# One program per engine for the routed experts and the last stage of a fused attention and mixture-of-experts block

## The chip, the cores and the metric

The kernel runs on one core of a Trainium2 chip. The metric is the time of one execution on the device in microseconds (us), taken as the median over several runs. The engines are TensorE (PE in the rows, its weight loads PEld), VectorE (DVE), ScalarE (ACT), GpSimd (POOL) and SyncE (SP), which issues most of the transfers.

## The reference

64 images are cut into 196 overlapping windows each, every window is multiplied by a weight matrix, and 32 text rows are appended, which gives 228 rows of 192 channels for an image. Then:

```
h = h + attention(layernorm(h))
h = h + ffn(layernorm(h))

def ffn(x):                                   # per row
    shared = square(relu(x @ w_fc_sh)) @ w_proj_sh
    scores = sigmoid(x @ router_w.T)          # 8 experts
    idx = top_k(scores + balance_bias, 2)
    tw = scores[idx] / (sum(scores[idx]) + 1e-20)
    routed = sum over the 2 of tw * (square(relu(x @ w1[e])) @ w2[e])
    return shared + routed
```

All of it is float32. Products marked high and low in the kernel split a float32 operand into a rounded part and a remainder, so that three fast products stand in for one exact one.

## The kernel before

Four stages run one after the other; each is a block of its own, in which every engine has one program, and between two blocks all engines wait for each other.

1. `embed_patches` (98 chunks of 128 windows) writes h to `seq_dram`. The text rows are loaded into `words` by GpSimd, normalised, and stored by GpSimd.
2. `attention_and_routing` (64 images) does attention, adds it to h (`h1`), stores h1, normalises it on GpSimd (`x2`), picks two experts for a row, and scatters the normalised row with an indirect transfer to a slot of its expert (`slots_dram`). A row of slots is 192 channels, a destination number and the first expert's number. SP also stores the whole `x2` with the two scores (`x_dram`, 196 columns).
3. `routed_experts` runs 122 tiles of 256 slots. Step t of TensorE's program transposes tile t+2 (`tp_x`), does the up product of tile t+1 (`hp_x`, 12 matmuls) and the down product of tile t (`yp_x`). ScalarE rounds the transposed tile (`xT_high_x`) and the weights (`w_high_x`) and takes relu; VectorE forms the remainders (`xT_low_x`, `w_low_x`), squares (`hT_x`), copies `yp_x` to `y_x`, and works out the destination (`dest`). GpSimd sends y to `y_rows_dram` with two indirect transfers for a tile.
4. `shared_expert_and_sum` runs 38 units of 384 rows: it loads x, h1, the two scores and the two routed rows of each row, does the shared expert (transpose `tp_c`, up `hp_c`, down `yp_c`), makes gates from the scores, and adds gate times routed row for both experts (six `hs_c` instructions of VectorE), then stores.

In stage 3 TensorE's program says which part of the next tile it waits for:

```
pe.wait_ge(w_parts, t + 2)
pe.wait_ge(x_parts, t + 2)
wait(pe, sq_done, t)
```

`w_parts` is counted up by VectorE's `w_low_x` (L1101), which comes in VectorE's program after `xT_low_x` (L1096) and `dest` (L1098) of the same tile; `xT_low_x` waits for ScalarE's `xT_high_x` (L1118). All engines but TensorE's weight loads take their instructions strictly in the order of the program.

Of the kernel before, what the change touches and what calls it, by code (L numbers as in the profile page):

```python
# [13 lines left out]
CH = 192  # L14
# [17 lines left out]
def embed_patches(nc, patches, w_tok, txt, seq, ident):  # L32
# [18 lines left out]
    with ExitStack() as ctx:  # L51
# [10 lines left out]
        words = sb("words", [m, n_txt, SEQ])  # L62
# [8 lines left out]
        zpad_set, rest_out, words_out, words_in, consts = sem("zpad_set"), sem("rest_out"), sem("words_out"), sem("words_in"), sem("consts_e")  # L71
# [25 lines left out]
        def _(sp):  # L97
# [33 lines left out]
            sp.wait_ge(words_out, 32)  # L131
# [19 lines left out]
        def _(dve):  # L151
# [33 lines left out]
            def text():  # L185
                dve.wait_ge(words_in, 32)
                spread(TXT_AT + 1, words, *all_)
# [5 lines left out]
        def _(pool):  # L193
# [5 lines left out]

            def load_text():  # L200
                for gg in range(2):
                    pool.dma_start(words[B * gg:B * gg + B, :, 0:CH], txt.rearrange("b (u g) c -> g b u c", g=2)[gg, :, :, :]).then_inc(words_in, 16)
# [15 lines left out]
            def chunk(k, i):  # L218
                if isinstance(k, int) and k == 2 and i == 0:
                    load_text()  # L220
                if not isinstance(k, int) or k * RING + i >= 2:
                    rows(k, i - 2)
            def text():
                finish(TXT_AT + 1, words, *all_)
                pool.wait_ge(row_ready, TXT_AT + 1)
                for gg in range(2):
                    pool.dma_start(seq[:, 128 * gg + 126 - n_txt:128 * gg + 126, :], words[B * gg:B * gg + B, :, :]).then_inc(words_out, 16)
# [5 lines left out]
        def _(act):  # L233
            def chunk(k, i):
# [3 lines left out]
                if isinstance(k, int) and k == i == 0:  # L238
                    round_w(1)

# [12 lines left out]
def attention_and_routing(nc, seq, w_qkv, w_proj, b_proj, router_t, bias,  # L253
                          h1_out, x2_out, slots, tile_i, texp, ident):
# [19 lines left out]
    with ExitStack() as ctx:  # L274
# [10 lines left out]
        stats2, mv2 = sb("stats2", [128, 2, 6]), sb("mv2", [128, 2, 2])  # L285
        vare2, rstd2 = sb("vare2", [128, 2]), sb("rstd2", [128, 2])
# [15 lines left out]
        h1 = [sb(f"h1_{i}", [128, 2, CH]) for i in range(2)]  # L302
# [18 lines left out]
        empty = sb("empty", [128, 2 * E, SLOTS // 128, ROW])  # L321
# [37 lines left out]
        x2_st = [sem(f"x2_st{i}") for i in range(4)]  # L359
# [40 lines left out]
        def _(sp):  # L400
# [9 lines left out]
            def step(k, c):  # L410
                s = 4 * k + c
                if is_image(k, c - 1):
                    sp.wait_ge(h1_ready, s)
# [6 lines left out]
                if is_image(k, c - 3):  # L420
                    sp.wait_ge(x2_ready, s - 2)
                    sp.wait_ge(weight_ready, s - 2)
                    store(x2_out[s - 3, :, :], x2[(c - 3) % 4], x2_st[(c - 3) % 4])
# [21 lines left out]
            for i in range(4):  # L445
                sp.wait_ge(x2_st[i], 48 * (B // 4))

        @block.gpsimd
        def _(pool):
# [43 lines left out]
            def rsqrt(b, mv_, var_, rstd_, got, done):  # L493
# [3 lines left out]
                pool.tensor_tensor(rstd_[:, :], var_[:, :], mhalf[:, :], ALU.pow).then_inc(done, 1)  # L497

            def step(k, c):
                s = 4 * k + c  # L500
                if s in (2, 3):
                    half = slice(E * (s - 2), E * (s - 1))
                    pool.memset(empty[:, half, :, 0:CH], 0.0)
                    pool.memset(empty[:, half, :, CH + 1], -1.0)
                    pool.iota(empty[:, half, :, CH], pattern=[[SLOTS, E], [1, SLOTS // 128]], base=2 * T + E * (s - 2) * SLOTS,
                              channel_multiplier=SLOTS // 128, allow_small_or_imprecise_dtypes=True).then_inc(empty_set, 1)
                if is_image(k, c - 1):
                    i = (c - 1) % 4
                    rsqrt(s - 1, mv2, vare2, rstd2, ln2_mv, ln2_rstd)
                    wait(pool, x2_st[i], 48 * (k + (c - 1) // 4))  # L510
# [3 lines left out]
                    for t in range(2):  # L514
                        pool.tensor_scalar(x2[i][:, t, 0:CH], h1[(c - 1) % 2][:, t, :], mv2[:, t, 0:1], rstd2[:, t:t + 1],  # L515
# [7 lines left out]
                if is_image(k, c - 4):  # L523
                    i = c % 4
                    pool.wait_ge(x2_ready, s - 3)
                    pool.wait_ge(pos_ready, s - 3)
                    pool.sem_inc(begun, 1)
                    for n in range(2):
                        for t in range(J):
                            pool.indirect_dma_start(slots, bass.IndirectOffsetOnAxis(ap=posi[i % 2][:, n, t:t + 1], axis=0),  # L530
                                                    x2[i][:, t, 0:ROW], None).then_inc(sent[i], 16)
# [230 lines left out]
        def _(dve):  # L762
# [112 lines left out]
            def step(k, c):  # L875
# [29 lines left out]
                def spread(stats_, mv_, of, got, done, b):  # L905
                    for t in range(2):
                        last = dve.bn_stats(stats_[:, t, :], of[:, t, :])
# [3 lines left out]
                    for t in range(2):  # L911
                        last = dve.bn_aggr(mv_[:, t, :], stats_[:, t, :])
# [470 lines left out]
```

## Time and profile before

| | |
|---|---|
| median of 3 runs | 1797.67 us (1795.46 to 1802.51) |
| profiled execution, own time | 1801.75 us |
| its span (first to last instruction) | 1800.1 us |
| PE, PEld, DVE, ACT, POOL busy | 92%, 86%, 78%, 57%, 54% |
| HBM read, written | 194.46 MB, 99.16 MB |

Stages by the trace: embedding to 375 us, attention 383 to 1179 us, routed experts 1186 to 1585 us, last stage 1588 to 1800 us. The busy shares are averages over stages with different limits, so each stage is read by itself. A busy TensorE is not one at its peak, since its matmuls overlap in the records.

### The profile page before, as it was taken

The page shows a single profiled execution, that of the slowest core. Times are in us where ns is not written, and L with a number is a line of the kernel's source. Part 1 is how long each engine was busy: PE and PEld are TensorE (multiplying, and loading weights), DVE is VectorE, ACT ScalarE, POOL GpSimd, SP SyncE. Part 2 cuts the span into 40 slices and gives each one's busy share as a digit, 9 for nine tenths or more (in the row PEclk, how much of TensorE's full clock was granted, in tenths as well). Part 3 has the DMA queues.
Part 4 walks back from the last instruction along what each step waited for, and adds up shares of the span by engine and source line. Part 5 has one row for each costly group of instructions (what it writes and reads, how often), then busy time and mean ns, then how long its engine had stood idle before and what let it go on. Part 6 is the DMA issues. An engine that isn't in the chain of part 4 may idle for free. (4 is left out here: it accounts for less than half of the span.)

```text
span 1800.1 us, 52108 instructions
## 1 busy us (share of the span) xinstructions
PE 1652.7 (92%) x17620; PEld 1539.8 (86%) x17620; DVE 1409.7 (78%) x4208; ACT 1024.2 (57%) x1941; POOL 976.0 (54%) x1295
## 2 busy tenths in 40 slices
PE   6899999969999999999999999559999999969998
PEld 5889999958888888888888888459999999958887
DVE  4677888847888888888888888648888888838888
ACT  3343444437777777777777777224555455525554
POOL 2566877733566555565565565636566666621110
PEclk9999999989999999999999999679999999969999
DMA  7877777611333222222222222257777777759996
GB/s 193 251 266 239 275 248 250 229 49 38 90 100 94 83 83 85 82 83 84 82 84 84 83 84 78 91 154 218 218 219 219 219 218 218 210 177 285 300 290 222
DMA packets 168433, 295.91 MB, mean 164 GB/s; under 512 B 39661, under 2 KB 118938, under 8 KB 168140
## 3 DMA queue, kind: packets, MB, share of 16 engines
q1 hardware_dynamic: 134636, 217.90, 40.8%
q0 software_dynamic: 27584, 63.82, 11.2%
q10 hardware_dynamic: 6048, 12.00, 1.8%
q8 instruction: 102, 1.67, 0.4%
q14 instruction: 63, 0.52, 0.1%
HBM read 194.46 MB, written 99.16 MB: 163 GB/s over the span
## 5 line engine op out<-in xcount | busy, mean ns | idle before, releaser
L143 PE MATMUL emb_ps<-w_tok_parts,pat_high 121*128 121x384 f32 x1176 | 342.6, 364 | 29.8 <-DVE pat_low L175 29.8
L1016 POOL DMA_INDIRECT y_rows_dram<-y_x,dest_i x244 | 234.9, 963 | 170.2 <-DVE y_x L1087 129.5
L530 POOL DMA_INDIRECT slots_dram<-x,posi x256 | 255.1, 996 | 131.1 <-issue 131.1
L145 PE MATMUL emb_ps<-w_tok_parts,pat_low 121*128 121x192 f32 x1176 | 296.7, 252 | 0.0
L237 ACT ACTIVATE pat_high<-pat 121x1536 fp32r<-121x1536 f32 x98 | 146.0, 1489 | 202.5 <-DMA pat<-patches 192.9
L143 PEld LDWEIGHTS emb_ps<-w_tok_parts,pat_high 121*128 121x128 f32 x1176 | 224.0, 190 | 33.5 <-issue 20.3
L145 PEld LDWEIGHTS emb_ps<-w_tok_parts,pat_low 121*128 121x128 f32 x1176 | 227.7, 194 | 0.0
L175 DVE TENSOR_TENSOR pat_low<-pat,pat_high 121x1536 fp32r<-121x1536 f32 x98 | 172.3, 1759 | 35.3 <-ACT pat_high L237 32.8
L1076 PE MATMUL yp_x<-w_x,hT_x 96*128 96x192 f32 x976 | 178.8, 326 | 0.1
L207 POOL TENSOR_TENSOR vare_one<-mv_one,eps 128x1 f32<-128x1 f32 x98 | 121.6, 1241 | 100.1 <-DVE mv_one L169 100.1
L1118 ACT ACTIVATE xT_high_x<-tp_x 96x512 fp32r<-96x512 f32 x122 | 72.5, 594 | 167.7 <-PE tp_x L1057 167.7
L1076 PEld LDWEIGHTS yp_x<-w_x,hT_x 96*128 96x128 f32 x976 | 156.9, 190 | 0.4 <-issue 0.4
L1067 PE MATMUL hp_x<-xT_high_x,w_high_x 96*96 96x256 f32 x488 | 147.9, 303 | 0.0
L515 POOL TENSOR_SCALAR x<-h,mv,rstd 128x192 f32<-128x192 f32 x128 | 128.8, 1007 | 20.9 <-POOL rstd L497 18.8
L1067 PE MATMUL hp_x<-xT_low_x,w_high_x 96*96 96x256 f32 x488 | 137.9, 282 | 0.0
L1067 PE MATMUL hp_x<-xT_high_x,w_low_x 96*96 96x256 f32 x488 | 137.5, 282 | 0.0
L1096 DVE TENSOR_TENSOR xT_low_x<-tp_x,xT_high_x 96x512 fp32r<-96x512 f32 x122 | 83.8, 687 | 67.6 <-ACT xT_high_x L1118 67.6
L692 ACT ACTIVATE pT<-py 128x512 f32<-128x512 f32 (+1 forms) x128 | 103.9, 812 | 55.0 <-PE py L562 55.0
L884 DVE TENSOR_REDUCE rowmax<-sc 128x8 f32<-128x504 f32 (+1 forms) x128 | 120.5, 942 | 16.9 <-PE sc L663 16.0
L697 ACT ACTIVATE prob<-prob 128x504 f32<-128x504 f32 (+1 forms) x128 | 106.7, 834 | 39.1 <-DVE prob L889 37.8
L576 PE MATMUL py<-vbd,pT 128*64 128x34 f32 x3072 | 115.1, 227 | 8.4 <-ACT pT L692 2.6
L889 DVE TENSOR_TENSOR prob<-sc,rowmax 128x504 f32<-128x504 f32 (+1 forms) x128 | 120.4, 941 | 2.3
(223 smaller groups left out, 4616.5 us busy)
## 6 DMA issues: line engine op xcount, KB each, us to landing
pat<-patches SPq DMA_DIRECT2D x98, 726.0 KB
w_x<-w_experts SPq DMA_DIRECT2D x122, 288.0 KB
x_x<-slots_dram SPq DMA_DIRECT2D x122, 194.0 KB
y_c<-y_rows_dram SPq DMA_DIRECT2D x38, 576.0 KB, 6.7
h_sb<-seq_dram SPq DMA_DIRECT2D x64, 194.0 KB, 2.5
x_c<-x_dram POOLq DMA_DIRECT2D x38, 288.0 KB, 6.0
hs_c<-h_dram SPq DMA_DIRECT2D x38, 288.0 KB, 4.4
out_dram<-hs_c ACTq DMA_DIRECT2D x38, 288.0 KB, 4.0
```

The source lines that it names most:

```text
L143: pe.matmul(ps[i][:, :, :].rearrange("p a c -> p (a c)"), high[i][:, t, :], w_parts[:, t, :, :].rearrange("p a c -> p (a c)"), start=(t == ...
L145: last = pe.matmul(ps[i][:, 0, :], low[i][:, t, :], w_parts[:, t, 0, :], start=False, stop=(t == kt - 1))
L175: dve.tensor_tensor(low[i][:, :, :], pat[i][:, :, :], high[i][:, :, :], ALU.subtract).then_inc(low_ready, 1)
L207: pool.tensor_tensor(vare[:, :], mv[:, :, 1], eps[:, 0:n], ALU.add).then_inc(ln_chain, 1)
L237: act.activation(high[i][:, :, :], pat[i][:, :, :], ACT.Copy).then_inc(high_ready, 1)
L515: pool.tensor_scalar(x2[i][:, t, 0:CH], h1[(c - 1) % 2][:, t, :], mv2[:, t, 0:1], rstd2[:, t:t + 1], ALU.subtract, ALU.mult)
L530: pool.indirect_dma_start(slots, bass.IndirectOffsetOnAxis(ap=posi[i % 2][:, n, t:t + 1], axis=0), x2[i][:, t, 0:ROW], None).then_inc(sent ...
L884: dve.tensor_reduce(rmax[n][:, :, :], scores_of(n), AXX, ALU.max).then_inc(rmax_ready, 1)
L889: dve.tensor_tensor(prob[n][:, :, :, 0:KEYS], scores_of(n), rmax[n][:, :, :].rearrange("p r (h o) -> p r h o", o=1) .to_broadcast([128, (R ...
L1016: pool.indirect_dma_start(y_rows, bass.IndirectOffsetOnAxis(ap=dest_i[c % R][:, n:n + 1], axis=0), y[c % R][:, n, :], None).then_inc(y_st[ ...
L1067: last = pe.matmul(hp[i][0:KC, m, :], wp[i][:, cc, m * KC:(m + 1) * KC], xp[i][:, cc, :], start=(cc == n == 0), stop=(cc == 1 and n == 2))
L1076: last = pe.matmul(yp[c % 2][:, n, 0:CH], hT[c % 2][:, cc, n * 128:(n + 1) * 128], w[c % R][:, 1, cc, :], start=(cc == 0), stop=(cc == 1))
```

## The change

- **Slots and gates.** A row of slots carries the two scores as well (196 columns instead of 194), and GpSimd's sends wait for the scores. `x2` is no longer stored. Mean and reciprocal deviation are written next to h1 and stored with it (194 columns instead of 192).
- **Routed experts.** Six buffers instead of four. VectorE works out the gate of each slot; the copy of `yp` moves to ScalarE, which scales it by the gate, one instruction for each of the two halves.
- **Last stage.** x is formed on GpSimd from h1's rows with the stored mean and deviation. The channels are split 128+64 instead of 96+96, and the 64 channels' high and low parts are stacked into 128 rows of one operand, so that the up product takes 10 matmuls instead of 12. The routed rows come already scaled: VectorE adds both and h1 with two instructions, and the shared expert with a third.
- **One block.** Stages 3 and 4 are one block with shared PSUM banks; each engine goes straight on. h1's first four units are loaded while stage 3 ends; x of unit 0 is formed before the last send. The loads of y wait until all sends have landed.
- **Text.** The text is loaded by ScalarE's queue as long rows (16 text rows to a partition), ScalarE copies it into `words`, and GpSimd stores it with four transfers of 776-byte pieces.

```
 def routed_experts
-    R, I = 4, SLOTS // 128
+    R, I = 6, SLOTS // 128
...
     on_vector, step:
-        if is_tile(k, c - 1): take(k, c - 1)      # dest_i, y <- yp
         dve.tensor_tensor(xT_low[i][:, :, :], tp[i][0:KC, :, :], xT_high[i][:, :, :], ALU.subtract).then_inc(x_parts, 1)
-        dve.scalar_tensor_tensor(dest[(c + 2) % R][:, :], x[(c + 2) % R][:, :, CH + 1], texp[:, bass.ds(t + 2, 1)],
-                                 x[(c + 2) % R][:, :, CH], ALU.not_equal, ALU.add).then_inc(dest_ready, 1)
+        for to, column, first, second in ((dest_i[r], CH, ALU.not_equal, ALU.add), (gate_1, ROW, ALU.is_equal, ALU.mult),
+                                          (gate_2, ROW + 1, ALU.not_equal, ALU.mult)):
+            dve.scalar_tensor_tensor(to[:, :], x[r][:, :, CH + 1], of, x[r][:, :, column], first, second)
+        dve.scalar_tensor_tensor(gate_sum[:, :], x[r][:, :, ROW], 1e-20, x[r][:, :, ROW + 1], ALU.add, ALU.add).then_inc(gate_parts, 1)
+        dve.wait_ge(gate_parts, 2 * t + 5)
+        dve.tensor_tensor(gate_1[:, :], gate_1[:, :], gate_2[:, :], ALU.add)
+        dve.reciprocal(gate_sum[:, :], gate_sum[:, :]).then_inc(gate_parts, 1)
+        dve.wait_ge(gate_parts, 2 * t + 6)
+        dve.tensor_tensor(gate[r][:, :], gate_1[:, :], gate_sum[:, :], ALU.mult).then_inc(dest_ready, 1)
         dve.wait_ge(w_high_done, t + 3)
         dve.tensor_tensor(w_low[i][:, :, :], w[(c + 2) % R][:, 0, :, :], w_high[i][:, :, :], ALU.subtract)\
            .then_inc(w_parts, 1)
...
     on_scalar:
+    def take(k, c):
+        act.wait_ge(dn_mm, R * k + c + 1)
+        act.wait_ge(dest_ready, R * k + c + 1)
+        wait(act, y_st[c % R], 16 * I * (k + c // R))
+        for n in range(I):
+            last = act.activation(y[c % R][:, n, :], yp[c % 2][:, n, 0:CH], ACT.Copy, scale=gate[c % R][:, n:n + 1])
+        last.then_inc(y_ev, 1)
...
 def shared_expert_and_sum
     on_sync:
+        def load_h(k, c):
+            wait(sp, routed_added, 2 * u - 6)
+            sp.dma_start(hs[i][:, :, :], rows_of(h1_rows, u)).then_inc(hs_in[i], 16)
+        def step(k, c):
+            if not isinstance(k, int) or u >= 4:
+                load_h(k, c)
+            wait(sp, summed, u - 3)
+            sp.dma_start(y[i][:, :, :, :], ...)
+        for c in range(4):
+            load_h(0, c)
+        y_stored(sp)
...
     on_gpsimd:
+            for j in range(J):
+                last = pool.tensor_scalar(x[c % 2][:, j, :], hs[i][:, j, 0:CH], hs[i][:, j, CH:CH + 1], hs[i][:, j, CH + 1:SEQ],
+                                          ALU.subtract, ALU.mult)
...
     on_vector:
+        dve.tensor_tensor(y[i][:, :, 0, :], y[i][:, :, 0, :], y[i][:, :, 1, :], ALU.add).then_inc(routed_added, 1)
+        dve.tensor_tensor(y[i][:, :, 0, :], y[i][:, :, 0, :], hs[i][:, :, 0:CH], ALU.add).then_inc(routed_added, 1)
+        dve.tensor_tensor(res[i][:, :, :], yp[c % 2][:, 0:J, 0:CH], y[i][:, :, 0, :], ALU.add).then_inc(summed, 1)
...
 def experts
+        @block.gpsimd
+        def _(pool):
+            routed_gpsimd(pool, lambda: shared_gpsimd(pool, True))
+            shared_gpsimd(pool, False)
```

VectorE's program in the loop over routed tiles, one step before the change (dest: destination, y_x: the tile's result):

```order
L1086 CAST dest_i<-dest 128x2 [waits y_st2,dn_mm_x]
L1087 COPY y_x<-yp_x 128x384
L1095 REGISTER_ALU
L1096 TENSOR_TENSOR xT_low_x<-tp_x,xT_high_x 96x512 [waits x_high_x]
L1098 ISA [waits y_ev]
L1098 SCALAR_TENSOR_TENSOR dest<-x_x,texp 128x2
L1101 TENSOR_TENSOR w_low_x<-w_x,w_high_x 96x384 [waits w_high_done]
L1107 TENSOR_TENSOR hT_x<-relu_x,hp_x 96x512 [waits dn_mm_x,relu_ev_x]
```

The same step of VectorE after it (banks: the shared PSUM banks):

```order
L1078 TENSOR_TENSOR xT_low_x<-banks,xT_high_x 96x512 [waits x_high_x]
L1084 ISA [waits dest_ready,y_st1]
L1084 SCALAR_TENSOR_TENSOR dest_i<-x_x,texp 128x2
L1084 SCALAR_TENSOR_TENSOR gate<-x_x,texp 128x2 x2
L1085 SCALAR_TENSOR_TENSOR gate_sum<-x_x 128x2
L1086 ISA
L1087 TENSOR_TENSOR gate<-gate 128x2 [waits gate_parts]
L1088 RECIPROCAL gate_sum<-gate_sum 128x2
L1089 REGISTER_ALU
L1090 TENSOR_TENSOR gate<-gate,gate_sum 128x2 [waits gate_parts]
L1092 TENSOR_TENSOR w_low_x<-w_x,w_high_x 96x384 [waits w_high_done]
L1098 TENSOR_TENSOR hT_x<-relu_x,banks 96x512 [waits dn_mm_x,relu_ev_x]
```

The copy and the cast are gone from the front of the step, and seven small instructions stand between `xT_low_x` and `w_low_x`, where one stood. ScalarE's step before and after:

```order
L1118 ACTIVATE xT_high_x<-tp_x 96x512 [waits up_mm_x,x_tr_x]
L1120 ACTIVATE w_high_x<-w_x 96x384 [waits w_in_x0]
L1124 ACTIVATE relu_x<-hp_x 96x512 [waits sq_done_x,up_mm_x]
```

```order
L1107 ACTIVATE y_x<-banks,gate 128x192 [waits dest_ready,dn_mm_x]
L1107 ACTIVATE y_x<-banks,gate 128x192
L1117 ACTIVATE xT_high_x<-banks 96x512 [waits up_mm_x,x_tr_x]
L1119 ACTIVATE w_high_x<-w_x 96x384 [waits w_in_x0]
L1123 ACTIVATE relu_x<-banks 96x512 [waits sq_done_x,up_mm_x]
```

The two scaled copies of the previous tile's result now stand ahead of `xT_high_x`. Last, TensorE's up product of a unit in the last stage after the change (before: 12 matmuls of 96x384):

```order
L1297 MATMUL banks<-xT_high_c,w_high_c 128x384 [waits sq_a_c,x_high_c]
L1297 MATMUL banks<-xT_high_c,w_low_c 128x384
L1297 MATMUL banks<-xT_low_c,w_high_c 128x384 [waits x_parts_c]
L1297 MATMUL banks<-xT_high_c,w_high_c 128x384 [waits x_parts_c]
L1297 MATMUL banks<-xT_high_c,w_low_c 128x384
L1297 MATMUL banks<-xT_high_c,w_high_c 64x384 [waits relu_b_ev_c]
L1297 MATMUL banks<-xT_high_c,w_low_c 64x384
L1297 MATMUL banks<-xT_low_c,w_high_c 64x384
L1297 MATMUL banks<-xT_high_c,w_high_c 64x384
L1297 MATMUL banks<-xT_high_c,w_low_c 64x384
```

It has two groups of five, the second with 64 output rows.

## Rows read from the trace of the kernel before

**Rows 1.** Windows: stretch: length, PE, PEld, DVE, ACT, POOL busy (instructions), clock, DMA share, GB/s.
```profile
450.00:1130.00 680.00, 647.76 (x10136) 573.97 (x10135) 576.29 (x2251) 521.13 (x1156) 408.96 (x522) 1.00 0.30 85
1210.00:1570.00 360.00, 360.00 (x2736) 356.01 (x2735) 293.18 (x684) 182.21 (x343) 219.56 (x228) 1.00 0.77 218
1616.00:1780.00 164.00, 161.32 (x982) 145.49 (x981) 138.39 (x363) 85.19 (x164) 22.48 (x30) 1.00 0.92 291
```

**Rows 2.** Timeline of one routed tile: start, us, engine, line, instruction.
```profile
1404.70 0.60 PE L1057 MATMUL tp_x<-ident,x_x 128*96 128x128 f32 x4
...
1405.05 0.36 PE L1067 MATMUL hp_x<-xT_high_x,w_high_x 96*96 96x256 f32 x1
...
1405.41 0.59 ACT L1118 ACTIVATE xT_high_x<-tp_x 96x512 fp32r<-96x512 f32 x1 [1.23 <-PE tp_x L1057]
...
1405.91 0.51 ACT L1120 ACTIVATE w_high_x<-w_x 96x384 fp32r<-96x384 f32 x1
...
1406.04 0.69 DVE L1096 TENSOR_TENSOR xT_low_x<-tp_x,xT_high_x 96x512 fp32r<-96x512 f32 x1 [0.42 <-ACT xT_high_x L1118]
...
1406.65 0.21 DVE L1098 SCALAR_TENSOR_TENSOR dest<-x_x,texp 128x2 f32<-128x2 f32 x1
1406.78 0.55 DVE L1101 TENSOR_TENSOR w_low_x<-w_x,w_high_x 96x384 fp32r<-96x384 f32 x1
...
1407.86 0.60 PE L1057 MATMUL tp_x<-ident,x_x 128*96 128x128 f32 x4
1408.06 0.16 DVE L1086 CAST dest_i<-dest 128x2 int32<-128x2 f32 x1
```

**Rows 3.** Groups of ScalarE by form: instruction, count, busy us, mean ns, idle before.
```profile
L713 ACT ACTIVATE kbd<-px,head_mask 128x512 f32<-128x512 f32 x128 | 80.0, 675 | 3.5 <-PE px L546 3.5
...
L728 ACT ACTIVATE xn<-h_sb 128x192 f32<-128x192 f32 x128 | 62.2, 533 | 23.5 <-DMA h_sb<-seq_dram 23.5
...
L748 ACT ACTIVATE x_high<-px 128x512 fp32r<-128x512 f32 x64 | 37.9, 591 | 0.8 <-PE px L633 0.8
```

**Rows 4.** Timeline of VectorE in the last stage.
```profile
1701.58 0.15 DVE L1221 SCALAR_TENSOR_TENSOR total_c<-wt_c 128x3 f32<-128x3 f32 x1
1701.76 0.18 DVE L1223 RECIPROCAL total_c<-total_c 128x3 f32<-128x3 f32 x1
1701.97 0.17 DVE L1225 TENSOR_TENSOR wt_c<-wt_c,total_c 128x6 f32<-128x6 f32 x1
1702.05 0.76 DVE L1229 TENSOR_TENSOR hs_c<-yp_c,hs_c 128x576 f32<-128x576 f32 x1
```

**Rows 5.** The chain that ended last: start, us, what.
```profile
1589.25 3.63 DMA x_c<-x_dram
...
1596.48 4.13 PE hp_c L1265 x12
...
1621.12 2.35 PE hp_c L1265 x12
...
1786.69 2.26 PE hp_c L1265 x12
```

**Rows 6.** Timeline where the routed stage ends.
```profile
1576.76 3.15 PE L1076 MATMUL yp_x<-w_x,hT_x 96*128 96x192 f32 x16
...
1583.53 0.96 POOL L1016 DMA_INDIRECT y_rows_dram<-y_x,dest_i  x1 [0.30 <-issue]
```

**Rows 7.** Groups by form on GpSimd and VectorE.
```profile
L515 POOL TENSOR_SCALAR x<-h,mv,rstd 128x192 f32<-128x192 f32 x128 | 128.8, 1007 | 20.9 <-POOL rstd L497 18.8 <-DMA slots_dram<-x,posi 2.0
L207 POOL TENSOR_TENSOR vare_one<-mv_one,eps 128x1 f32<-128x1 f32 x98 | 121.6, 1241 | 100.1 <-DVE mv_one L169 100.1
...
L831 DVE TENSOR_TENSOR prod<-pick,sig 128x32 f32<-128x32 f32 x64 | 19.6, 306 | 0.0
```

**Rows 8.** Transfers of the page: count, KB each, median us to landing.
```profile
hs_c<-h_dram SPq DMA_DIRECT2D x38, 288.0 KB, 4.4
```

**Rows 9.** Waits between 80 and 140 us: us in total, times, longest.
```profile
PE emb_ps L143 <- DVE pat_low L175: 9.0, 4, 3.3
```

## What the change should do, predicted blind

> **What bounds the kernel now.** I read the windows first, one for each stage. TensorE is busy 648 of 680 us in attention, all of 360 us in the routed stage, and 161 of 164 us in the last stage, each at the full granted clock [rows 1]. The reader is to see that every stage is set by TensorE's own instructions, so that work taken off another engine is worth nothing by itself, and work given to one costs only if TensorE comes to wait for it. The timeline of one routed tile gives the period there: 1407.86 - 1404.70 = 3.16 us [rows 2]. The chain that ended last gives the period of the last stage: from unit 4 (1621.12) to unit 37 (1786.69) there are 33 periods, 5.02 us each [rows 5]. The same chain shows what the boundary between the two stages costs: TensorE ends its routed work at 1576.76 + 3.15 = 1579.9 us [rows 6], and its unit 0 starts at 1596.48, in which twelve matmuls take 4.13 us instead of 2.35, the sign of the lower granted clock [rows 5].
>
> I make the sum against the profiled execution, 1801.75 us (span 1800.1 and 1.65 around it). The median of the runs lies 4.1 us lower, at 1797.67, and I take that off at the end.
>
> **Attention: 0.** The stored x2 goes (128 larger and 64 small transfers), which SP issues and nobody on TensorE waits for, at a DMA share of 0.30 [rows 1]. h1 is now stored after GpSimd's deviation instead of after h1 itself, a few us later in a period of about 12 us (680 us for some 58 images), and its buffer is asked for again two images on. If that cover were gone, it would cost its lateness for each image, but I see no row that comes near.
>
> **Text: 0, between -5 and +4.** Four waits of TensorE for `pat_low`, together 9.0 us, fall between 80 and 140 us, where the text is loaded and normalised [rows 9]. The load's part may shrink with the long rows. But the store now has the short pieces, ScalarE has a copy of 3072 elements more, and the text's bytes are the same. The bounds are half of the 9 us given back, and as much again lost.
>
> **Boundary: -10.** Now the transpose of unit 0 starts when GpSimd has formed x(0): after the send before the last one, near 1582, three instructions of 1.0 us [rows 7] take it to 1585.3. Transpose, rounding and the first matmul follow 1.6 us later, so unit 0 starts at about 1587 instead of 1596.5. Then it stalls again: the last send starts behind x(0), so it ends 3 us later than the 1584.5 of [rows 6], at 1587.7; it lands near 1590, the loads of y are issued then and land some 5 us later (h rows need 4.4 us [rows 8]). VectorE's two adds hold up its square of unit 1, so unit 2 starts at about 1598, and unit 4 at 1607.1 if the clock is full. It is 1621.12 now: a gain of 14. But TensorE is still idle for more than 5 us, and after the 13 us now the first four units took 24.6 us (1596.48 to 1621.12) instead of 4 x 5.02 = 20.1 [rows 5]. I count 4 us for that again, which leaves 10. Bounds: 3 (the clock low for longer, and the loads of y later) and 14.
>
> **Last stage, steady: -7.** Ten matmuls take the place of twelve. Twelve take 2.26 to 2.35 us [rows 5], so two are 0.38, and TensorE alone would run 5.02 - 0.38 = 4.64 us a unit, which gives 33 x 0.38 = 12.5 us. VectorE has three 384-column instructions (by the 512 columns of 0.69 and the 384 of 0.55 in [rows 2], 0.5 each) and three of 576 columns (0.76, [rows 4]), together 3.8 us: it fits, as do GpSimd's 3.0. But h's rows have become the start of a long chain. The load of h for unit u stands in SP's queue behind the load of y of unit u-1, which waits for the sum of unit u-5. From there: 0.5 to issue, 5 to land (4.4 in [rows 8], with a y load ahead of it), x 3.0 to 4.5, transpose and wait for its turn on TensorE 2.9, and 11.3 from the unit's first matmul to its sum (a period, relu, square, remainders, two adds, the sum, in VectorE's order). That is 22.7 to 24.2 us in five periods, 4.54 to 4.84. I take 4.8: 33 x 0.22 = 7 us. Bounds: 12.5, and 0 for a chain of 25.1.
>
> **GpSimd beside VectorE.** The two adds of VectorE have both operands in SBUF, and GpSimd now computes beside them. The trace shows who loses: a GpSimd addition on 128x1 elements takes 1241 ns on average where it falls beside `pat_low`, more than 192 columns take in attention (1007), while VectorE's `prod`, beside GpSimd's x, takes 306 ns where small instructions take 150 to 180 [rows 4, 7]. So VectorE loses 0.15 at most, GpSimd what VectorE uses (0.7 to 1.5 us a unit, in the 4.5 above). The Trainium skill's page SBUF — State Buffer (section Who interferes with whom) says that whichever of the two starts first holds the shared ports for its whole instruction and the other fully blocks. The trace agrees where VectorE is first; by that rule VectorE would also wait for GpSimd's whole instruction, which is the fourth rival below.
>
> **Tail: -4.** From the first matmul of the last unit to the end of the span it is now 1800.1 - 1786.69 = 13.4 us [rows 5]. After: 1.9 up, 4.1 for two down products, 0.8 for one sum, 2.6 for the store, 9.4. Six instructions and the three on the gates are gone from behind the last product.
>
> **Routed experts: +12.** This is the disputed term. VectorE gives up the cast and the copy and takes six more small instructions, ScalarE takes two more; both still fit in 3.16 us (ScalarE 1.7 + 0.7, VectorE about 2.7). What changes is the time from a tile's transpose (S = 1404.70) to its `w_low_x`, for which the up product of the next step waits. Now [rows 2]: ScalarE starts at S + 0.71, VectorE at 1.34, `w_low_x` at 2.08, and it ends at 2.63. It is needed at 3.16 + 0.35 = 3.51: a slack of 0.9 us. After:
> - The two scaled copies start when the down product is done, S + 0.20 (the cast now, 1408.06 - 1407.86). A copy with a scale from SBUF takes 675 ns where a plain one takes 591, so 84 for the pointer; xn, with two pointers and 192 columns, takes 533, so one pointer 449 [rows 3]. They overlap by 0.09 (1405.41 + 0.59 against 1405.91), and PSUM as a source may save a little: 0.34 each. ScalarE's rounding starts at 0.20 + 0.68 = 0.88.
> - VectorE starts 0.63 later, 1.51. The first small instruction starts 0.61 after that, the two others with `texp` and the sum 0.13 apart (0.39), then as in [rows 4] 0.18, 0.08, 0.21 and 0.08 with their waits: 1.55 in place of 0.74. `w_low_x` starts at 3.06, ends at 3.61, and TensorE starts 0.1 later, 3.71.
>
> That is 0.20 too late. A late up product moves its own step and only the next transpose, so two periods grow by the excess: 3.71 + 2.81 (up and down product, 1407.86 - 1405.05) = 6.52 for two, 3.26 for one, +0.10. With some 117 steady periods it is +12. Lower bound 0: the copies hide ahead of 0.71, small instructions at 0.08 each, 3.3 in all. Upper bound: copies of 0.53 without overlap, each small instruction its full 0.15 to 0.21: 4.6 in all, a period of 3.7, +66. I take the middle of the nearest rows, since every piece has a like one among them. ScalarE's work on the path is also in the Trainium skill's page ScalarE: Activation LUTs (section What ACT_TABLE_LOAD costs): 186 ns and 0.833 a column, 93 for each pointer, 93 of overlap. It would make the copies 0.35 each, as an estimate, and the term +13.
>
> **Sum.** 0 + 0 - 10 - 7 - 4 + 12 = -9: 1792.7 for the profiled execution, 1788.7 for the median; I say 1789.
>
> **Rivals.**
> - The routed stage keeps 3.16 us, because `w_low_x` comes before 3.51: 1777. The slack of 0.9 speaks for it, the sum of 1.0 against it; it needs 0.2 us less than I count.
> - The routed stage slows much more: with `w_low_x` ready at 4.2 the period is 3.5, +40 instead of +12, 1817. It needs the copies at their 0.53 and the waits of ScalarE and VectorE not hidden. The others give 21 us back, so from 4.03 on the kernel is slower than before by over 0.5%.
> - The last stage gains little: the chain over h's rows holds 5.0 us a unit, or the clock stays low for as long as now. With half of each it is 1797, with all of both 1803. The 4.54 to 4.84 above speak against the first, the long idle for the second.
> - VectorE blocks for GpSimd's whole instruction at both adds: 3.8 + 2 = 5.8 us a unit, +33 against 4.8, 1822. `prod` speaks against it.
>
> **Chances.** Forecast 0.40 (its own range 1780 to 1797), the first rival 0.24, the second 0.13, the third 0.19, the fourth 0.04. About 0.5%, 9 us, is what a measurement of this kernel can tell from no change: the bounds are 1788.7 and 1806.7. The forecast lies on the lower one, so a little over half of it counts as faster (0.22), with 0.23 of the first rival and 0.02 of the third: 0.47. Slower are the second and fourth and a little of the third: 0.19. The rest, 0.34, is the same. A range of 1771 to 1812 leaves out the low end of the first rival and most of the second and fourth.
>
> **What would show it.** In the routed stage: a period of 3.26, TensorE waiting for `w_low_x` ahead of the up product, at 0.2 us in two periods; none of it in the first rival's case. At the boundary: unit 0 at 1587 plus the 12 us of the routed stage, and a wait for y before unit 2. In the last stage: 4.8 us between units, TensorE waiting for the transpose's x. In attention the same period. The prediction is wrong if the period of the routed stage lies outside 3.16 to 3.4, if a unit takes over 5 us, or if the embedding stage changes by more than 5 us.

## The result: 0.8% faster, near the forecast, in part by other terms than forecast

The changed kernel takes 1786.63 us in the median (15 runs, 1775.37 to 1811.08), the kernel before beside it 1801.01 us (15 runs). The ratio is 0.9918, with a 95% interval of 0.9895 to 0.9941. The forecast was 1789.0. It was worked out from a median of 1797.67 us before, so it stood for a gain of 8.7 us (a ratio of 0.9952); the gain measured is 14.4 us, more than that and outside of it by the interval. The profiled execution has a span of 1789.2 us against 1800.1. Ratios leave out a kernel's executions that took over 1.5% more than its fastest (one of these 15; below, three of the eight with y on ScalarE's queue, 1804 to 1829 us), and the profiles of that kernel and of the one with the second store are of such executions, 32 and 24 us over their medians, most of it in the embedding, which ended at 416 and 405 us, so that their later stages are read as those of the others.

The windows of the changed kernel, in the columns of [rows 1]:

```profile
450.00:1130.00 680.00, 657.86 (x10220) 582.87 (x10219) 585.23 (x2286) 527.47 (x1171) 413.97 (x525) 1.00 0.24 71
1200.00:1570.00 370.00, 370.00 (x2769) 358.00 (x2768) 301.20 (x1155) 254.72 (x576) 262.01 (x231) 1.00 0.77 216
1615.00:1780.00 165.00, 148.74 (x908) 135.14 (x907) 126.80 (x196) 71.25 (x130) 102.72 (x96) 0.98 0.73 229
```

In attention TensorE runs 10220 matmuls in 680 us, where it ran 10136. In the last stage it is busy for 149 of 165 us, where it was busy for 161 of 164: it has less to do and waits for others. Laid end to end, the stages account for the 10.9 us between the two spans (us; bounded by the starts of the first and last matmul named):

| | before | after | difference | forecast |
|---|---|---|---|---|
| start to last embedding product | 373.7 | 381.1 | +7.4 | 0 |
| first to last score product, attention | 739.3 | 730.7 | -8.6 | 0 |
| between the stages around attention | 79.8 | 77.9 | -1.9 | 0 |
| first up product to last down product, routed | 386.8 | 394.1 | +7.3 | +12 |
| last down product to unit 4 | 41.5 | 27.0 | -14.5 | -10 |
| unit 4 to unit 37 | 165.5 | 169.1 | +3.6 | -7 |
| unit 37 to the end | 13.5 | 9.3 | -4.2 | -4 |

The same routed tile in the timeline of the changed kernel, beside [rows 2]:

```profile
1402.59 0.60 PE L1048 MATMUL banks<-ident,x_x 128*96 128x128 f32 x4
...
1402.79 0.73 ACT L1107 ACTIVATE y_x<-banks,gate 128x192 f32<-128x192 f32 x2 [0.71 <-PE banks L1067]
...
1403.41 0.59 ACT L1117 ACTIVATE xT_high_x<-banks 96x512 fp32r<-96x512 f32 x1
...
1404.03 0.69 DVE L1078 TENSOR_TENSOR xT_low_x<-banks,xT_high_x 96x512 fp32r<-96x512 f32 x1 [0.62 <-ACT xT_high_x L1117]
...
1404.64 0.21 DVE L1084 SCALAR_TENSOR_TENSOR dest_i<-x_x,texp 128x2 int32<-128x2 f32 x1
1404.77 0.34 DVE L1084 SCALAR_TENSOR_TENSOR gate<-x_x,texp 128x2 f32<-128x2 f32 x2
...
1405.57 0.55 DVE L1092 TENSOR_TENSOR w_low_x<-w_x,w_high_x 96x384 fp32r<-96x384 f32 x1
...
1405.73 0.60 PE L1048 MATMUL banks<-ident,x_x 128*96 128x128 f32 x4
1406.17 0.36 PE L1058 MATMUL banks<-xT_high_x,w_high_x 96*96 96x256 f32 x1
```

`w_low_x` ends at 1406.12, 3.53 us behind the transpose, and the up product starts 0.44 us behind the next transpose, where it was 0.35. This is the forecast's chain, with its pieces a little shorter. The mean period is 3.210 us, from transposes at 1209.95 to 1569.51; before it was 3.160.

The chain that ended last shows the new bound of the last stage (start, us, what):

```profile
1591.90 3.69 PE banks L1297 x10
...
1605.64 4.46 DMA hs_c<-h_dram
...
1610.64 3.19 POOL x_c L1222 x3
...
1624.58 6.88 DMA hs_c<-h_dram
...
1736.18 5.29 DMA hs_c<-h_dram
...
1742.73 2.01 POOL x_c L1222 x2
...
1749.44 0.76 DVE res_c L1251
1750.21 0.33 SPq L1206
1750.58 5.23 DMA hs_c<-h_dram
1756.04 3.42 POOL x_c L1222 x3
```

From one load of h's rows to the next that it leads to, 1736.18 to 1750.58, are 14.4 us and three units; the eight such turns from 1647.30 to 1765.40 take 14.4 to 15.3 us, 14.76 in the mean. The load itself takes 4.5 to 6.9 us, and the slow one is followed by a gap of 2.09 us on TensorE:

```profile
1635.34 0.54 PE L1281 MATMUL banks<-ident,x_c 128*128 128x128 f32 x3 [2.09 <-POOL x_c L1222]
```

That unit took 8.1 us, as the granted clock fell with it (0.57 between 1636 and 1640 us), and the last but one, behind a load of 6.5 us, 9.2. The other units come in turns of 5.7, 4.7 and 4.3 us, 4.9 in the mean.

At the boundary TensorE waits 5.31 us for GpSimd's x(0):

```profile
1586.25 2.99 POOL L1222 TENSOR_SCALAR x_c<-hs_c 128x192 f32<-128x192 f32 x3
1589.39 0.88 PE L1281 MATMUL banks<-ident,x_c 128*128 128x128 f32 x3 [5.31 <-POOL x_c L1222]
```

### The profile page after: what moved, and what is told of

The parts are those of the page before. It is cut to its first block and busy times, and to the rows that moved or that the text cites. A ratio compares the mean times of both kernels' runs of the same rounds, so it can differ in the third digit from the quotient of the medians.

```text
span 1789.2 us, 52301 instructions
## 1 busy us (share of the span) xinstructions
PE 1646.6 (92%) x17544; PEld 1525.8 (85%) x17544; DVE 1403.7 (78%) x4510; ACT 1085.5 (61%) x2149; POOL 1111.2 (62%) x1373
## 5 line engine op out<-in xcount | busy, mean ns | idle before, releaser
L1010 POOL DMA_INDIRECT y_rows_dram<-y_x,dest_i x244 | 276.3, 1132 | 136.4 <-issue 105.6
L1067 PE MATMUL banks<-w_x,hT_x 96*128 96x192 f32 x976 | 178.8, 326 | 0.1
L1222 POOL TENSOR_SCALAR x_c<-hs_c 128x192 f32<-128x192 f32 x114 | 121.7, 1078 | 65.2 <-DMA hs_c<-h_dram 60.4
L1067 PEld LDWEIGHTS banks<-w_x,hT_x 96*128 96x128 f32 x976 | 156.8, 190 | 0.4 <-issue 0.4
L1058 PE MATMUL banks<-xT_high_x,w_high_x 96*96 96x256 f32 x488 | 147.6, 303 | 0.9 <-DVE w_low_x L1092 0.9
L1078 DVE TENSOR_TENSOR xT_low_x<-banks,xT_high_x 96x512 fp32r<-96x512 f32 x122 | 83.8, 687 | 81.2 <-ACT xT_high_x L1117 80.6
L1107 ACT ACTIVATE y_x<-banks,gate 128x192 f32<-128x192 f32 x244 | 89.2, 416 | 89.9 <-PE banks L1067 89.9
L512 POOL TENSOR_SCALAR x<-h 128x192 f32<-128x192 f32 x128 | 130.2, 1018 | 15.0 <-issue 11.4
L1058 PE MATMUL banks<-xT_high_x,w_low_x 96*96 96x256 f32 x488 | 137.9, 283 | 0.0
L1058 PE MATMUL banks<-xT_low_x,w_high_x 96*96 96x256 f32 x488 | 137.7, 282 | 0.0
```

The lines of the kernel that those rows point to most:

```text
L512: pool.tensor_scalar(x2[i][:, t, 0:CH], h1_i[:, t, 0:CH], h1_i[:, t, CH:CH + 1], h1_i[:, t, CH + 1:SEQ], ALU.subtract, ALU.mult)
L1010: pool.indirect_dma_start(y_rows, bass.IndirectOffsetOnAxis(ap=dest_i[c % R][:, n:n + 1], axis=0), y[c % R][:, n, :], None).then_inc(y_st[ ...
L1058: last = pe.matmul(hp[i][0:KC, m, :], wp[i][:, cc, m * KC:(m + 1) * KC], xp[i][:, cc, :], start=(cc == n == 0), stop=(cc == 1 and n == 2))
L1067: last = pe.matmul(yp[c % 2][:, n, 0:CH], hT[c % 2][:, cc, n * 128:(n + 1) * 128], w[c % R][:, 1, cc, :], start=(cc == 0), stop=(cc == 1))
L1222: last = pool.tensor_scalar(x[c % 2][:, j, :], hs[i][:, j, 0:CH], hs[i][:, j, CH:CH + 1], hs[i][:, j, CH + 1:SEQ], ALU.subtract, ALU.mult)
```

## The experiments

Each kernel was timed in five rounds beside the kernel before, and its ratio is against that. The stretches named are those of the table above, read from each kernel's profile.

### Attention: what gave 8.6 us?

In the kernel before, VectorE's search for the row maximum (`rowmax`) starts late. The timeline of VectorE and GpSimd, kernel before:

```profile
710.86 1.09 POOL L530 DMA_INDIRECT slots_dram<-x,posi  x1 [1.14 <-issue]
...
711.25 0.42 DVE L899 TENSOR_TENSOR o<-py,rden 128x256 f32<-128x256 f32 x1
...
711.98 0.68 DVE L884 TENSOR_REDUCE rowmax<-sc 128x8 f32<-128x504 f32 x1 [0.31 <-PE sc L663]
```

and of the changed kernel:

```profile
714.95 1.09 POOL L528 DMA_INDIRECT slots_dram<-x,posi  x1 [1.29 <-DVE posi L871]
...
715.23 0.42 DVE L897 TENSOR_TENSOR o<-py,rden 128x256 f32<-128x256 f32 x1
...
715.73 0.68 DVE L882 TENSOR_REDUCE rowmax<-sc 128x8 f32<-128x504 f32 x1
```

Before, `rowmax` starts when GpSimd's send has ended (710.86 + 1.09 = 711.95), 0.31 us behind `o`; after, it starts in the middle of the send. The page puts the wait down to TensorE's scores, though they end 0.14 us ahead of `o` in both. My first theory (A) was that the added wait on GpSimd shifts the send out of the way. Two kernels test it. The changed one without the wait:

```
-                    pool.wait_ge(weight_ready, s - 3)
                     pool.wait_ge(x2_ready, s - 3)
```

> The changed kernel without GpSimd's wait for the scores ahead of its first send (the wait for the positions behind it already covers the scores). Nothing else is changed; x2 is still not stored. Theory A (the port): in the kernel before, VectorE's search for the row maximum started in 44 of 55 images only when GpSimd's first indirect send had ended, 0.33 us late; the additional wait moved that send 0.1 us back, so that the search now starts ahead of whatever blocks it. Then this kernel shows the 0.33 us again in most images, attention takes about 739 us from first to last score product instead of 731, and the time rises by 8 us. Theory B (the traffic): attention became shorter because x2 is no longer stored and h1 is stored later. Then attention stays at 731 us and the time stays the same.

Attention took 730.3 us, the kernel 1785.45 us (0.9909, 0.9876 to 0.9942). The second is the kernel before with the same wait added:

> The kernel before with one wait more on GpSimd, for the scores, ahead of its first send; x2 is still stored. Theory A (the port): the 0.33 us ahead of the row maximum goes, attention takes 731 us instead of 739, the time falls by about 8 us. Theory B (the traffic): attention stays at 739 us, the time is unchanged.

Attention took 743.6 us and the kernel 1810.03 us (1.0052, 1.0024 to 1.0081): slower. Theory A fell on both sides. Its send starts about 0.1 us later, and `rowmax` waited 0.38 us instead of 0.33 (medians), again until the send's end. Two more kernels took the next candidates. The first has the line added in SyncE's step, behind a wait for the scores, with `h1_st` counted to match:

```
+                if is_image(k, c - 2):
+                    if not isinstance(k, int) or s >= 3:
+                        sp.wait_ge(weight_ready, s - 2)
+                    store(x2_out[s - 2, :, :], h1[(c - 2) % 2], h1_st[(c - 2) % 2])
```

> The changed kernel with a second store of h1 into a tensor that nobody reads, with three transfers for an image, issued by SyncE when the scores are ready. It stands for the stores of x2 that the change removed (the same number, 1% fewer bytes, the same queue, about the same time in the period). Theory B (the traffic of the removed stores costs attention its 8.5 us): first to last score product takes 739 us again instead of 731, and the wait of 0.33 us ahead of the row maximum comes back. Theory C (the form of GpSimd's send, or where things lie in SBUF): it stays at 731 us.

The other is the kernel before with whole rows of slots, and with GpSimd's wait for the scores:

```
-                                                    x2[i][:, t, 0:ROW], None).then_inc(sent[i], 16)
+                                                    x2[i][:, t, :], None).then_inc(sent[i], 16)
```

> The kernel before with rows of slots of 196 columns in place of 194, sent whole, and with the wait for the scores; x2 is still stored, the gates are still applied in the last stage. Theory C (GpSimd's send of part of a row holds VectorE's row maximum back until it has ended): attention takes 731 us instead of the 739 to 744 of the kernels with short rows, the wait ahead of the row maximum is gone. Theory B (the stores of x2): 739 to 744 us, the wait is there in most images.

With the second store attention took 751.9 us (1810.89 us, ratio 1.0035), with whole rows but x2 stored 742.4 us (1813.14 us, 1.0044). The stores are left, and the direct test is the kernel before without them. Its last stage loads h1's rows in place of x2's, so it leaves out the part of that stage that depends on x2:

```
-                    store(x2_out[s - 3, :, :], x2[(c - 3) % 4], x2_st[(c - 3) % 4])
...
-                    wait(pool, x2_st[i], 48 * (k + (c - 1) // 4))
```

> The kernel before without the stores of x2 and GpSimd's wait for them. The last stage reads h1's rows in place of x2's, and two columns of h1 in place of the scores, so that the part of the computation that depends on x2 is left out. Rows of slots are still 194 columns. Theory B (the stores of x2 cost attention its 8.5 us): first to last score product takes 730 to 731 us, as in every version of the changed kernel without a second store, and no wait is seen ahead of the row maximum; the time falls by about 9 us. Theory D (the later store of h1, or bn_aggr's new target, or where things lie in SBUF, makes the difference): 739 us or more.

Attention took 729.8 us, the kernel 1795.51 us (0.9944, 0.9911 to 0.9977). The waits of VectorE between 520 and 1100 us (us in total, times, longest) show where the time was. Kernel before:

```profile
DVE h L930 <- PE pw L591: 27.2, 49, 0.6
DVE rowmax L884 <- PE sc L663: 13.2, 40, 0.5
```

Kernel before with whole rows of slots:

```profile
DVE h L932 <- PE pw L593: 27.2, 49, 0.6
DVE rowmax L886 <- PE sc L665: 16.6, 46, 0.4
```

Kernel before without the stores of x2:

```profile
DVE h L923 <- PE pw L584: 27.7, 50, 0.6
DVE rden L888 <- PE py L569: 11.8, 50, 0.2
```

TensorE's waits in the same stretch show how it reaches the engine that sets the stage, in the kernel before:

```profile
PE pw L590 <- DVE oT L923: 10.9, 38, 0.3
PE pw L671 <- DVE o L899: 6.8, 27, 0.4
PE pw L671 <- issue: 4.5, 23, 0.2
```

and without the stores of x2, in full:

```profile
PE pw L664 <- DVE o L892: 11.5, 50, 0.5
```

The wait for `o` is the same in both. The wait for `oT`, which VectorE makes behind `rowmax`, is there with the stores only: 10.9 us in the 580 us looked at.

The row for `rowmax` is there whenever SyncE stores a second tensor for each image, and in none of the ten profiles without one, where attention took 729.8 to 730.7 us. In the second store's kernel it stands at 18.3 us, with 4.5 us more of VectorE waiting for that store itself, so its 751.9 us is more than the price of the removed stores (its ratio says the same: 1.0035 against 0.9918 is 21 us). That the stores cost the time is shown. How they hold `rowmax` back is not, and GpSimd's send need not be part of it. Between 450 and 1100 us 40 of the 44 late starts in the kernel before lie within 0.06 us of the end of a send, but in the kernel with the second store only 4 of 31 do; and in the kernel before most of them lie 0.32 to 0.34 us behind the end of SyncE's last issue, as closely.

### Routed experts

The seven small instructions go behind `w_low`:

```
                 .then_inc(x_parts, 1)
+                dve.wait_ge(w_high_done, t + 3)
+                dve.tensor_tensor(w_low[i][:, :, :], ...).then_inc(w_parts, 1)
                 r, of = (c + 2) % R, texp[:, bass.ds(t + 2, 1)]
...
                 dve.tensor_tensor(gate[r][:, :], gate_1[:, :], gate_sum[:, :], ALU.mult).then_inc(dest_ready, 1)
-                dve.wait_ge(w_high_done, t + 3)
-                dve.tensor_tensor(w_low[i][:, :, :], ...).then_inc(w_parts, 1)
```

> The changed kernel with VectorE's seven small instructions for destination and gate moved behind w_low, ahead of the square. Theory A (they hold back w_low, for which TensorE waits): w_low ends about 2.65 us after the transpose instead of 3.53, the period is 3.16 us again or a little less, the routed stage takes 383 us instead of 391, and the time falls by 7 us. Theory B (the period of 3.22 us comes from something else, say ScalarE's two scaled copies, or TensorE's own instructions): the stage keeps 389 to 391 us.

It takes 1778.5 us (0.9843, 0.9809 to 0.9877). First to last up product is 382.4 us, where the changed kernel has 391.0, and the period is 3.147 us. Its timeline:

```profile
1402.55 0.60 PE L1048 MATMUL banks<-ident,x_x 128*96 128x128 f32 x4
...
1403.99 0.69 DVE L1078 TENSOR_TENSOR xT_low_x<-banks,xT_high_x 96x512 fp32r<-96x512 f32 x1 [0.45 <-ACT xT_high_x L1117]
...
1404.60 0.54 DVE L1080 TENSOR_TENSOR w_low_x<-w_x,w_high_x 96x384 fp32r<-96x384 f32 x1
...
1405.70 0.60 PE L1048 MATMUL banks<-ident,x_x 128*96 128x128 f32 x4
```

`w_low_x` ends 2.59 us behind the transpose, and the next transpose comes after 3.15 us. The scaled copies are still in it and cost nothing.

### The last stage

ScalarE issues the load of y for unit u + 2 behind its store of unit u - 2, whose buffer it takes; SyncE keeps the loads of h and the first four of y:

```
     on_sync, step:
-            wait(sp, summed, u - 3)
-            sp.dma_start(y[i][:, :, :, :], ...)
...
     on_scalar, step:
                 store(k, c - 2)
+                if not isinstance(k, int) or u + 2 < units:
+                    load_y(act, k, c + 2)
```

> The changed kernel with the loads of the routed rows y issued by ScalarE behind its store of the unit whose buffer they take, so that SyncE's loads of h's rows stand behind no wait for a sum. Theory A (the long chain over h's rows sets the last stage): TensorE's gap of 1.1 us in every third unit goes, a unit takes 4.6 to 4.7 us instead of 4.9, and the stage is 7 to 10 us shorter. Theory B (GpSimd's x beside VectorE's adds, or VectorE itself, sets the pace): it stays at 4.9 us a unit.

It takes 1772.46 us (0.9803, 0.9769 to 0.9836). From unit 4 to unit 37 are 144.8 us, 4.39 a unit, less than the 4.6 to 4.7 expected: the 4.64 that I held for TensorE's own time was too high.

### The boundary

GpSimd forms x(0) in step 119, ahead of the sends of tiles 118 to 121:

```
+            if isinstance(k, int) and R * k + c == NT - 3:
+                between()
             if is_tile(k, c - 1):
                 send(k, c - 1)
         steps(pool, step)
-        between()
```

> The changed kernel with x of unit 0 formed on GpSimd three tiles earlier, ahead of the send of tile 118, in place of behind the send of tile 120. Theory A (TensorE's 5.3 us of idle time behind the last down product are the wait for x(0), and the loads of y start late because x(0) stands ahead of the last send): unit 0's up product starts about 2.5 us after the last down product ends instead of 7.8, the loads of y are issued 3 us earlier, and unit 4 starts 3 to 5 us earlier, which is also the gain. Theory B (the loads of y set the boundary, and what is gained ahead of them is lost while VectorE waits for them): unit 4 starts less than 2 us earlier.

It takes 1791.18 us (0.9939, 0.9912 to 0.9966). Unit 0 starts 2.9 us behind the start of the last down product instead of 8.1, but unit 4 after 27.3 us against 27.0, as theory B had it. The windows from the last down product to unit 4 show why. The changed kernel:

```profile
1584.00:1611.00 27.00, 19.66 (x108) 16.71 (x108) 14.06 (x24) 11.20 (x21) 20.01 (x20) 0.87 0.48 163
```

x(0) early:

```profile
1593.00:1620.00 27.00, 21.93 (x106) 18.13 (x106) 13.75 (x24) 11.21 (x21) 17.11 (x17) 0.75 0.48 166
```

TensorE shows more busy time for 2 matmuls fewer, since they last longer: the granted clock was 0.75 in the mean instead of 0.87. GpSimd, with x(0) ahead, had four tiles to send: its last send ended 5.8 us behind the down product (8.0 in the changed kernel), y(0) was added at 12.5 (14.5), and x(1) and y kept TensorE dry in units 0 and 1, which took 8.4 and 7.3 us. What started early ran out early, at a lower granted clock.

### The text, and the edits together

The text part as before, in the changed kernel:

```
-                    for half in range(2):
-                        act.dma_start(flat_text[...], txt[...]).then_inc(words_in, 16)
-                    act.activation(words[:, :, 0:CH], flat_text[:, :, :], ACT.Copy).then_inc(words_set, 1)
+                    for gg in range(2):
+                        pool.dma_start(words[B * gg:B * gg + B, :, 0:CH], txt.rearrange("b (u g) c -> g b u c", g=2)[gg, :, :, :])...
...
+                    pool.dma_start(seq[:, 128 * gg + 126 - n_txt:128 * gg + 126, :], words[B * gg:B * gg + B, :, :])...
```

> The changed kernel with the text part as before: loaded by GpSimd in 768-byte pieces straight into words, no copy on ScalarE, stored with two transfers of 12 KB pieces. Theory A (the new text part costs the embedding stage its 7 us): the last row sum of the embedding is at 374 to 376 us instead of 381 to 385, and TensorE's gap of 6.3 us near 80 us is 3.3 again. Theory B (the stage's end varies by that much from run to run whatever the text part does): it stays at 381 to 385 us, or one profile can't tell.

It took the embedding to 376.7 us, the kernel to 1788.06 us (0.9929, 0.9896 to 0.9962): no gain in time over the changed kernel. Both successful edits together:

> The changed kernel with both edits that each helped: the small instructions for the gates behind w_low, and the loads of y issued by ScalarE. Theory A (they bear on different stages and add up): the routed stage takes 382 to 383 us from its first to its last up product, a unit of the last stage 4.39 us, and the time is 8 us + 18 us below the changed kernel, about 1760 us. Theory B (what TensorE gains in one stage it gives back through the lower clock or the transfers): above 1770 us.

It takes 1759.62 us (0.9742, 0.9694 to 0.9790), 1.8% below the changed kernel: routed 381.9 us, 4.38 us a unit. Its windows:

```profile
1200.00:1570.00 370.00, 370.00 (x2824) 365.78 (x2823) 307.88 (x1173) 259.98 (x589) 223.14 (x233) 1.00 0.77 222
...
1612.00:1750.00 138.00, 137.70 (x883) 129.54 (x882) 119.91 (x190) 68.61 (x126) 98.36 (x96) 1.00 0.86 270
```

TensorE is busy for 137.7 of 138 us. Now it sets the last stage: a busy share alone would not show that, as the kernel before had 161 of 164 us (see below), but the gaps for x are gone and a unit takes 4.38 to 4.41 us in all four kernels with this edit. The same with the old text part, made with the same edit as above:

> The kernel with both edits, and the text part as before. It stands beside the one with the new text part on the same chip. Theory A (the new text costs 5 us, the difference of the embedding's ends in the profiles so far, 379 on average against 384): 5 us faster than its neighbour. Theory B (the stage's end wanders by more than the text is worth): the intervals of the two overlap nearly wholly.

1760.82 us (0.9749, 0.9705 to 0.9793): the same. The embedding ended at 374.4 us in its profile, and at 386.4 in its neighbour's. In all, it ended between 373.7 and 382.8 us with the old text part (six profiles) and between 381.1 and 399.0 with the new one (six; the two others, 405 and 416, are those named above). The profiles speak for a cost of the new text, the times of two pairs don't show one. It stays open.

Last, x(0) early once more, with VectorE's first adds moved behind the square of unit 1:

```
+            if isinstance(k, int) and u == 0:
+                return
+            if isinstance(k, int) and u == 1:
+                add_routed(0, 0)
+                add_shared(0, 0)
+                add_routed(0, 1)
+                return
             add_routed(k, c)
```

> The kernel with both edits, with x of unit 0 formed three tiles earlier, and with VectorE's first adds (which wait for y) moved from step 0 into step 1, so that TensorE has unit 2 to work on while y lands. Theory A (x early alone gained nothing since VectorE waited for y in step 0 and TensorE ran dry at the lower clock): unit 4 starts about 21 us behind the end of the last down product in place of 27 to 28, and the time is 5 us below its neighbour. Theory B (TensorE still runs dry, as all that it can do ahead of y is 3 units): less than 2 us.

1763.1 us (0.9748, 0.9702 to 0.9794), no gain: unit 4 starts 30.3 us behind the start of the last down product. TensorE waited 3.47 us for GpSimd's x(1), which stands behind four tiles' sends:

```profile
1601.80 0.90 PE L1291 MATMUL banks<-ident,x_c 128*128 128x128 f32 x3 [3.47 <-POOL x_c L1226]
```

The window of the boundary, with the granted clock at 0.77:

```profile
1592.00:1622.00 30.00, 22.33 (x107) 17.39 (x106) 13.67 (x25) 11.19 (x21) 18.52 (x20) 0.77 0.48 164
```

## Why the forecast held, and which of its steps did not

- **The total** fits by luck in part. It is -10.9 against -9 in the profiled execution, where two terms that I counted at nothing were +7.4 and -8.6 and cancelled, and three others missed by 4.5 to 10.6 us with both signs. By the medians it is -14.4 against -8.7, and 1786.63 lies so near 1789 because the kernel before also came out higher, at 1801.01 instead of 1797.67. The mechanisms of the second half are those that I named. A total that fits shows little by itself.
- **Attention, 0: wrong.** The step that failed is "nobody on TensorE waits for" the stores. Nobody waited for them by name, but 13.2 us of VectorE's waits ahead of `rowmax`, and behind them 10.9 us of TensorE's for `oT`, came and went with them. I took the price of a transfer to be its wait, and none was named.
- **Text, 0: open.** The embedding changed by more than the 5 us that I had named as the limit. That was my own condition for a wrong prediction, and it was met; but its end varies by 9 us between profiles with the old text part and by 18 us with the new one.
- **Routed, +12: the mechanism was right, the size was not.** It measured +7.3, and 3.21 us for 3.26. The pieces: rounding at 0.82 (forecast 0.88), remainder at 1.44 (1.51), `w_low_x` ended at 3.53 (3.61), the up product at 3.58 (3.71). By the forecast's own formula 3.58 + 2.81 = 6.39 gives 3.20. For a scaled copy I had 0.34 from rows, and 0.35 as an estimate from the Trainium skill's page ScalarE: Activation LUTs (section What ACT_TABLE_LOAD costs). The profile doesn't tell the two apart, as the rounding started 0.06 to 0.08 us sooner than with either. My upper bound was summed wrongly by 2 us: 3.7 us for 117 periods are +64, not +66. The first rival (3.16 kept) missed by little: the up product started 0.44 us behind the next transpose instead of 0.35.
- **Boundary, -10: right in kind.** Unit 0 starts at 8.1 us behind the start of the last down product, y is issued at 9.4. It gave 14.5, since the 4 us that I took off for the low clock were not lost: the first four units took 18.9 us, where they had taken 24.6.
- **Steady, -7: the loop was named rightly, its size was not.** The step that failed is the term 33 x 0.22. The loop closes over three units and not over the five that I had: in VectorE's order the sum of unit u - 2 stands behind the remainders of unit u, and lets SyncE go on to h of unit u + 3. Its mean is 14.76 us, 4.92 a unit where I took 4.8, so that in two profiles without a late unit (the old text, and the gates late) the 33 units take 162.7 us, 2.8 less than before. Here two late units, for which the term had no room, turned it into +3.6. The 4.64 beside it, for TensorE alone, failed too, because it took 5.02 as TensorE's own time. With the loop cut TensorE needs 4.39. In the kernel before its up product stood behind VectorE's remainder, and the records, whose ends are modelled, covered most of the wait:

```profile
1700.70 0.95 DVE L1209 TENSOR_TENSOR xT_low_c<-tp_c,xT_high_c 96x768 fp32r<-96x768 f32 x1 [0.64 <-ACT xT_high_c L1293]
1701.79 0.41 PE L1265 MATMUL hp_c<-xT_high_c,w_high_c 96*96 96x384 f32 x1
```

  The first matmul starts 0.13 us behind the end of the remainder, in the median of 33 units too, and 0.42 us behind the start of the last down matmul, where the down matmuls start 0.16 apart. The change lets the first two matmuls go ahead of the remainders, and with both edits the first starts 0.03 us behind the last down matmul's start:

```profile
1700.14 0.49 PE L1315 MATMUL banks<-w_s,hT_b_c 128*128 128x192 f32 x2
1700.33 0.47 PE L1300 MATMUL banks<-xT_high_c,w_high_c 128*128 128x384 f32 x1
```

- **GpSimd beside VectorE: right in kind.** The adds take 0.76 and 0.94 us in the median beside GpSimd's instructions (0.76 alone), a loss of up to 0.19 where I had 0.15 at most, and GpSimd's instructions of 1.0 us take up to 1.6. So VectorE does not block for a whole one, and the fourth rival is out. The Trainium skill's page SBUF — State Buffer (section Who interferes with whom) says that a VectorE instruction with two SBUF inputs contends with a GpSimd instruction that reads SBUF, and calls the shared port pair an exclusive lock. The trace agrees that they contend. It does not show a lock for the whole instruction on these adds, and the measurement decides.
- **Tail, -4: right,** 4.2.

## What to carry to other kernels

A store that nobody waits for can still cost: test its removal alone, and don't book it at zero because no wait names it. When TensorE waits for the last of several small pieces, put those that it doesn't need behind that piece: the order of seven instructions of 0.15 to 0.21 us was worth 8.6 us here. When a load stands in a queue behind one that waits for a result, follow the loop round; moving one of the two to another queue gave more (0.5 us a unit) than the matmuls that the change had saved.

## What the runs showed of the hardware

- GpSimd's indirect send and VectorE's row maximum, which reads PSUM, run beside each other in the changed kernel, in all 56 images between 450 and 1100 us. Where SyncE has a second store in each image, the row maximum starts late: in the kernel before in 44 of 56 images, mostly by 0.3 to 0.4 us. The cause is open.
- At the boundary TensorE's granted clock was 0.67 in the mean in the kernel before, 0.87 in the changed one and 0.75 with x(0) early, where it started sooner and waited between the units:

```profile
1580.00:1621.00 41.00, 24.13 (x114) 21.23 (x114) 12.46 (x29) 12.08 (x22) 10.43 (x13) 0.67 0.60 193
```

- The landing of the same load of h's rows varies between 4.5 and 6.9 us in one chain. Where the loop has no slack, the one of 6.88 us was followed by a TensorE wait of 2.09 us.
